# Raw rows of two units in the prologue, transfers on three queues, and a shared correction of units 0 and 1

**Profile.** The page is one execution under the profiler, slowest core; times in us unless marked ns, Lnnn a source line. Parts: engine busy times, 40 slices in busy tenths (PEclk is TensorE's granted clock), DMA queues, the critical chain, the costliest instruction groups (busy, mean ns, idle before and its releaser), DMA issues. The chain is left out here.

```text
span 805.4 us, 17662 instructions
## 1 busy us (share of the span) xinstructions
PE 731.3 (91%) x5701; PEld 503.2 (62%) x5701; DVE 617.6 (77%) x1549; ACT 514.7 (64%) x970; POOL 401.4 (50%) x684
## 2 busy tenths in 40 slices
PE   5437799999999999999999999999877879999995
PEld 3235466666666666666666666666435658988884
DVE  4835798899989998999899889989806575565565
ACT  4621377777777777777777777776663753445563
POOL 8346657765776577657766776672201820000004
PEclk9759799999999999999999999999997889999999
DMA  6568778777867887788688777875006000000001
GB/s 186 149 195 259 229 227 268 219 216 244 254 205 221 231 260 206 226 247 244 200 233 248 239 204 231 250 231 167 1 1 166 3 1 2 1 1 1 1 1 52
DMA packets 166857, 131.27 MB, mean 163 GB/s; under 512 B 13408, under 2 KB 156384, under 8 KB 166768
## 3 DMA queue, kind: packets, MB, share of 16 engines
q1 hardware_dynamic: 165936, 129.68, 54.2%
q0 software_dynamic: 256, 0.33, 0.2%
q10 hardware_dynamic: 576, 0.13, 0.1%
HBM read 89.02 MB, written 40.83 MB: 161 GB/s over the span
## 5 line engine op out<-in xcount | busy, mean ns | idle before, releaser
L842 ACT ACTIVATE probs<-tps 128x512 f32<-128x512 f32 x512 | 278.4, 597 | 118.3 <-PE tps L740 97.3
L925 DVE TENSOR_REDUCE st<-nat 128x1 f32<-128x640 f32 (+1 forms) x256 | 217.9, 851 | 0.0
L657 POOL TENSOR_SCALAR fix<-cmask,raw 128x128 f32<-128x128 f32 x248 | 95.4, 403 | 159.0 <-ACT raw L864 159.0
L921 DVE CUSTOM_DVE_ANT_0 near<-nat,skew 128x384 f32<-128x384 f32 (+1 forms) x256 | 132.4, 517 | 53.8 <-PE nat L705 31.1
L692 PE MATMUL nat<-kst,qst 126*128 126x192 bf16 (+7 forms) x1056 | 156.0, 271 | 10.3 <-DMA pskew<-skew_ring 7.0
L661 POOL TENSOR_TENSOR raw<-raw,fix 128x1024 f32<-128x1024 f32 x62 | 146.6, 2364 | 5.2
L733 PE MATMUL tps<-qst,kst 128*128 128x512 bf16 (+3 forms) x512 | 140.2, 306 | 1.6 <-ACT probs L842 0.9
L776 PE MATMUL pv<-probs,vst 128*32 128x512 f32 x1024 | 137.3, 608 | 0.8 <-ACT probs L842 0.8
L740 PE MATMUL tps<-ident,near 128*128 128x128 f32 x704 | 129.0, 275 | 0.0
L692 PEld LDWEIGHTS nat<-kst,qst 126*128 126x128 bf16 x1056 | 78.9, 97 | 67.8 <-issue 38.2
L1417 DVE SCALAR_TENSOR_TENSOR hg<-pf,b,h3b 128x512 f32<-128x512 f32 x64 | 47.7, 747 | 65.4 <-ACT h3b L1298 60.1
(11 more groups left out here) (190 smaller groups left out, 1024.0 us busy)
## 6 DMA issues: line engine op xcount, KB each, us to landing
skew_ring<-raw SPq DMA_DIRECT2D x64, 512.0 KB, 4.1
skew<-skew_ring SPq DMA_DIRECT2D x32, 1024.0 KB, 6.4
pskew<-skew_ring SPq DMA_DIRECT2D x64, 512.0 KB, 6.0
kst<-kparts SPq DMA_DIRECT2D x32, 96.0 KB
skew_ring<-zeros SPq DMA_DIRECT2D x1, 2048.0 KB
kst<-kparts SPq DMA_DIRECT2D x32, 64.0 KB
qparts<-probs SPq DMA_DIRECT2D x6, 256.0 KB, 3.2
kparts<-probs SPq DMA_DIRECT2D x6, 256.0 KB, 4.2
```

The costliest lines, as they stand in the source:

```text
L657: last = nc.gpsimd.tensor_scalar(fix[:, t, :], mask[:], r[:, kind, t, col:col + 1], 0.0, ALU.mult, ALU.add)
L842: nc.scalar.activation(probs[:, n, :], tps[n % 2][:], ACT.Exp, scale=SCALE).then_inc(exp_done, 1)
L921: nc.vector.tensor_tensor_reduce(out=near[u % 2][:, t, x0:x1], in0=nat[t % 2][:, 0:hi - lo], in1=skew[u % 2][:, t, x0:x1], scale=1.0, scal ...
L925: nc.vector.reduce_max(st[:, t, 1:2], nat[t % 2][:, hi - lo:T], AX_X).then_inc(far_done, 1)
```

**Old kernel.**

| | before |
|---|---|
| time, median of 3 (lowest to highest) | 804.41 us (804.16 to 806.56) |
| the profiled execution: time / span | 807.13 us / 805.4 us |
| TensorE (PE) busy | 731.3 us, 91% |
| VectorE (DVE) busy | 617.6 us, 77% |
| ScalarE (ACT) busy | 514.7 us, 64% |
| GpSimd (POOL) busy | 401.4 us, 50% |

**Reference program.**

```python
Q, K, V = (_heads(x @ W.T + b) for ...)
rel = jnp.arange(t)[None, :] - jnp.arange(t)[:, None]
rel_pos = jnp.clip(rel + 64, 0, 127)
p2c_pos = jnp.clip(-rel + 64, 0, 127)
scores = jnp.einsum('bhqd,bhkd->bhqk', Q, K) * scale
c2p = take_along_axis(einsum('bhqd,shd->bhqs', Q, pos_key) * scale, rel_pos)
p2c = take_along_axis(einsum('bhkd,shd->bhks', K, pos_query) * scale, p2c_pos)
probs = softmax(scores + c2p + swapaxes(p2c))
x = layernorm(x + (probs @ V) @ Wo.T + bo)
x = layernorm(x + moe_top2(x))
```

**Patch.** The prologue computes the positional table ahead of Q and K, and its sync queue loads the raw rows of units 0 and 1. GpSimd issues half of the table's K rows and the constant rows. ScalarE issues the unit loads of units 0 and 1 and the stores of batch 1's parts, at the start of slot 0. VectorE takes over clears from GpSimd and corrects kind 0 of units 0 and 1, while GpSimd corrects kind 1 of both. The warm-up has 96 products in place of 80.

```diff
-WARM_UP = 80
+WARM_UP = 96
...
+def store_parts(queue, scr, keep, which, b):
+
+    parts = split_parts(keep)[1]
+    for part in range(3):
+        dst = bass.AP(scr[("qparts", "kparts")[which]], (b * H * 3 + part) * DK * T,
+                      [[3 * DK * T, H], [T, DK], [1, T]])
+        queue.dma_start(dst, parts[which][:, part, b * T:(b + 1) * T]).then_inc(keep["parts_stored"][b], 16)
...
-        CHUNKS = [(0, 0), (1, 0), (0, 1), (2, 0), (1, 1)]
+        CHUNKS = [(0, 0), (1, 0), (0, 1), (1, 1), (2, 0)]
...
         @block.sync   # prologue
-            store_chunk(0)
-
             sp.wait_ge(pos_split, 1)
             for part in range(3):
                 sp.dma_start(scr["tab"][part], posparts[:, part, :]).then_inc(tab_out, 16)
-            store_chunk(1)
+            for c in range(2):
+                sp.wait_ge(split, c + 1)
+                store_parts(sp, scr, keep, c, 0)
             sp.wait_ge(tab_out, 48)
             sp.wait_ge(padded, PADS)
-            table_rows(sp, 0, K_ORDER, stored)
+            table_rows(sp, 0, K_ORDER, range(3), stored)
 
             sp.wait_ge(keep["parts_stored"][0], 16 * 6)
-            load_parts(sp, scr["qparts"], 0, Q_ORDER, keep["rawq"][0], keep["raw_in"][0])
-            load_parts(sp, scr["kparts"], 0, K_ORDER, keep["rawk"][0], keep["raw_in"][0])
-            store_chunk(2)
-            store_chunk(3)
-            store_chunk(4)
-
-            sp.wait_ge(rows_set, 4)
-            for dst in (keep["kst"][B_R:B_R + 6, :, 0, :], keep["kst"][B_L:B_L + 6, :, 1, :],
-                        keep["qst"][BASE_ROWS:ONES_ROWS, :, :]):
-                rows = dst.shape[0]
-                sp.dma_start(dst, zrow[0:rows, :].unsqueeze(1).to_broadcast([rows, 4, T])).then_inc(keep["rows_in"], 16)
-
-            sp.wait_ge(stored, 16 * (1 + 6))
+            for u in range(2):
+                load_parts(sp, scr["qparts"], u, Q_ORDER, keep["rawq"][u], keep["raw_in"][u])
+                load_parts(sp, scr["kparts"], u, K_ORDER, keep["rawk"][u], keep["raw_in"][u])
+
+            sp.wait_ge(stored, 16 * (1 + 3))
...
         @block.scalar   # attention
             for s in slots():
+                if s == 0:
+
+                    act.wait_ge(keep["parts_stored"][0], 16 * 6)
+                    act.wait_ge(keep["far_stored"], 16)
+                    for u in range(EARLY):
+                        unit_loads(act, u)
+                    for which in range(2):
+                        store_parts(act, scr, keep, which, 1)
...
         @block.vector   # attention
+            for i in range(2):
+                for c in (0, NEAR - HALF):
+                    nc.vector.memset(skew[i][:, :, c:c + HALF], 0.0).then_inc(zeroed, 1)
+                for c in (0, HALF + NT // 2 * 2 * S):
+                    nc.vector.memset(pskew[i][:, :, c:c + HALF], 0.0).then_inc(zeroed, 1)
...
+            for u in range(EARLY):
+                v.wait_ge(raw_copied, 4 * u + 2)
+                if u >= 1:
+                    v.wait_ge(rel_early, u)
+                r, tmp = raw[u], near[1][:, :, 0:S]
                 for t in range(NT):
-                    last = nc.vector.tensor_scalar(tmp[:, t, :], mask[:], r[:, kind, t, col:col + 1], None, ALU.mult)
+                    last = nc.vector.tensor_scalar(tmp[:, t, :], keep["cmask"][:], r[:, 0, t, S - 1:S], None, ALU.mult)
                 last.then_inc(fix_early, 1)
-                v.wait_ge(fix_early, kind + 1)
-                nc.vector.tensor_tensor(r[:, kind], r[:, kind], tmp, ALU.subtract).then_inc(rel_early, 1)
-            v.wait_ge(rel_early, 2)
+                v.wait_ge(fix_early, u + 1)
+                nc.vector.tensor_tensor(r[:, 0], r[:, 0], tmp, ALU.subtract).then_inc(rel_early, 1)
+            v.wait_ge(rel_early, EARLY)
```

More of the change, by code:

```diff
@@ L58, in load_parts, with split_parts @@
                                                          [[T, parts * DK]] + sides + [[1, T]])).then_inc(done, 16)
+def split_parts(keep):
+    room = keep["probs"][:].rearrange("p n q -> p (n q)").bitcast(BF16)
+    return room, [room[:, w * 3 * B * T:(w + 1) * 3 * B * T].rearrange("p (k t) -> p k t", k=3) for w in range(2)]
+def store_parts(queue, scr, keep, which, b):
[4 more added lines that the diff above has]
+        queue.dma_start(dst, parts[which][:, part, b * T:(b + 1) * T]).then_inc(keep["parts_stored"][b], 16)
 def prologue(nc, a, scr, keep):
@@ L81, in prologue @@
         rest = sb("rest", [P, 3, T])
-        room = keep["probs"][:].rearrange("p n q -> p (n q)").bitcast(BF16)
-        parts = [room[:, w * 3 * B * T:(w + 1) * 3 * B * T].rearrange("p (k t) -> p k t", k=3) for w in range(2)]
+        room, parts = split_parts(keep)
         pos = sb("pos", [P, 2, S])
@@ L109, in prologue, with table_rows @@
         block = ctx.enter_context(nc.Block())
-        CHUNKS = [(0, 0), (1, 0), (0, 1), (2, 0), (1, 1)]
-        W_T, QK0, POS, QK1, FAR_AT, V_AT, STEPS = 4, 6, 10, 11, 15, 17, 21
+        CHUNKS = [(0, 0), (1, 0), (0, 1), (1, 1), (2, 0)]
+        FAR_CHUNK = 4
+        W_T, POS, QK0, QK1, FAR_AT, V_AT, STEPS = 4, 6, 7, 11, 15, 17, 21
         PADS = 10
-        def table_rows(queue, which, order, done):
-            for r, part in enumerate(order):
+        def table_rows(queue, which, order, rows, done):
+            for r in rows:
+                part = order[r]
                 src = bass.AP(scr["tab"], part * P * 2 * S + which * S, [[2 * S, DK], [DK * 2 * S, H], [1, S]])
@@ L227, in _ @@
             pool.wait_ge(padded, PADS)
-            table_rows(pool, 1, Q_ORDER, tab_in)
-            pool.wait_ge(tab_in, 16 * 6)
+            table_rows(pool, 1, Q_ORDER, range(6), tab_in)
+            table_rows(pool, 0, K_ORDER, range(3, 6), tab_in)
+            pool.wait_ge(rows_set, 4)
+            for dst in (keep["kst"][B_R:B_R + 6, :, 0, :], keep["kst"][B_L:B_L + 6, :, 1, :],
+                        keep["qst"][BASE_ROWS:ONES_ROWS, :, :]):
+                rows = dst.shape[0]
+                pool.dma_start(dst, zrow[0:rows, :].unsqueeze(1).to_broadcast([rows, 4, T])).then_inc(keep["rows_in"], 16)
+            pool.wait_ge(split, FAR_CHUNK + 1)
+            pool.dma_start(scr["far"][:], farparts).then_inc(keep["far_stored"], 16)
+            pool.wait_ge(tab_in, 16 * 9)
         @block.tensor
@@ L268, in project @@
                         step += 1
-            pe.wait_ge(copied, QK0)
-            project(0)
+            pe.wait_ge(copied, POS)
             o = bank()
@@ L275, in _ @@
             step += 1
+            project(0)
             project(1)
@@ L324, in evacuate @@
                 elif step < FAR_AT:
-                    bb, i = (0, step - QK0) if step < POS else (1, step - QK1)
+                    bb, i = (0, step - QK0) if step < QK1 else (1, step - QK1)
                     which, g = i // 2, 2 * bb + i % 2
@@ L342, in second @@
                 nc.scalar.activation(chunk_part(*CHUNKS[c], 1), rest[:, c % 3, :], ACT.Copy).then_inc(second_part, 1)
-            for step in range(QK0):
+            for step in range(POS):
                 evacuate(step)
             act.wait_ge(b_in, 64)
-            evacuate(6)
+            evacuate(POS)
             evacuate(7)
+            evacuate(8)
             first(0)
-            evacuate(8)
             evacuate(9)
+            evacuate(10)
             first(1)
-            evacuate(POS)
             second(0)
@@ L356, in _ @@
             evacuate(12)
+            second(1)
             first(2)
-            second(1)
             evacuate(13)
             evacuate(14)
+            first(3)
             second(2)
+            second(3)
             evacuate(15)
             evacuate(16)
-            first(3)
             first(4)
-            second(3)
             second(4)
@@ L404, in _ @@
                     nc.vector.memset(x.bitcast(F32), 0.0).then_inc(padded, 1)
-            rest_of(0)
-            rest_of(1)
             v.wait_ge(copied, POS + 1)
@@ L416, in _ @@
             last.then_inc(ends_set, 1)
-            third(0)
             step(nc.vector.tensor_copy(posparts[:, 0, :], posrel[:]))
             rest_parts(posrel[:], posrest[:], [posparts[:, i, :] for i in range(3)], pos_split)
+            rest_of(0)
+            rest_of(1)
+            third(0)
             third(1)
@@ L423, in _ @@
             third(2)
+            third(3)
             rest_of(4)
-            third(3)
             third(4)
@@ L514, in unit, with unit_loads @@
             return 0 <= u < UNITS
+        EARLY = SLOTS_BEFORE
         def rel_count(u, kind):
-            return 2 * (u - 1) + kind + 1
+            return u + 1 if u < EARLY else EARLY + 2 * (u - EARLY) + kind + 1
+        def unit_loads(queue, u):
+            i = u % 4
+            done = unit_in[i]
+            load_parts(queue, scr["qparts"], u, Q_ORDER, qst[i], done)
+            load_parts(queue, scr["kparts"], u, K_ORDER, kst[i], done)
+            for kind, dst in enumerate((qst[i][A_L:A_L + 3], qst[i][A_R:A_R + 3], kst[i][B_L:B_L + 3, 0],
```

(44 more changed lines are left out.)

**Estimate beforehand.** The prediction took TensorE to bound the middle, with change only ahead of unit 2, where it waits for transfers. Prologue 7 us, way to first product no gain, unit 1's wait 0 to 2 us: 797 us, range 793.5 to 801.5.

**After the run.** Change in run time: +1.2%.

| | before | changed |
|---|---|---|
| time, median (lowest to highest) | 804.28 us (803.07 to 806.56), 4 runs | 815.12 us (813.95 to 817.59), 4 runs |
| ratio, 95% interval | | 1.0123 (1.0100 to 1.0145) |
| the profiled execution: time / span | 807.13 / 805.4 us | 815.01 / 813.3 us |

A forecast was written before the change was run, and what follows sets the result against it.

The forecast's parts named there:

- The prologue was to end near 39.5 us, 7 us earlier: End of the prologue: sync queue finishes near 37 to 38 us, VectorE then starts attention near 39.5, 7 us earlier.
- the 6.4 us foreseen: Sync queue in the prologue: unit 1's raw rows come in, taken at the 3.2 us that unit 0's took.
- From the boundary to the first product 20 to 22 us, no gain: From attention's start to unit 0's first product: 20 to 22 us against 21.5 before, so no gain.
- the three costs: Before unit 0's first product: VectorE's added clears, GpSimd's slower pass, batch 1's stores meeting the skewed loads; no sizes.
- two gains: Before unit 0's first product: two corrections run side by side, ring stores no longer queue behind unit loads; no sizes.
- Unit 1's wait was to go: Ahead of unit 1: TensorE's 7.0 us wait and the half clock behind it should go; 0 to 2 us credited.
- unit 2 to become the place of the wait: Ahead of unit 2: the wait and low clock move here, since it needs GpSimd's last correction, a store and a load.
- an untouched distance: From unit 0's first product to GpSimd's last correction for unit 2: 14.8 us, taken as unchanged.
- The strongest way to the other side: ScalarE's 26 transfers and batch 1's stores delay unit 0's loads and skewed reads some 9 us: 806 us; slower 0.04.
- The steady units and the feed-forward stage keep their times: Middle of the kernel: TensorE has almost no idle time and the diff changes nothing there, so times stay.

**Why the prediction was wrong.**

The forecast was 797 us; the changed kernel took 815.12 us against 804.28, a ratio of 1.0123. The main cause is that the moved work meets other work in time, on the transfer engines and between VectorE and GpSimd. The forecast's gain, a prologue 7 us shorter, did not come (it became 0.65 us longer), in the main since GpSimd's two clears held VectorE's conversions of the positional table. The loss over the kernel before lies in two stages: from the start of attention to unit 0's first product 28.0 us instead of 21.5, and slot 1 (from unit 1's to unit 2's first product) 18.9 us instead of 13.9, less 2.4 us won in slot 0.

Three edits show this, each made alone. Batch 1's 1.5 MB of stores started in the same microsecond as the load of unit 0's skewed rows; issued later, they left the first product at 23.5 us after the start of attention (the boundary, in what follows) and the time at 811.8 us. With slot 1's subtractions on ScalarE, out of GpSimd's way, slot 1 took 15.8 us and the kernel 812.0 us. With GpSimd's two clears on VectorE attention started 4.75 us earlier and the kernel took 809.4 us. All three together took 806.7 us, 9.2 us nearer to the kernel before; but there an earlier start of attention, by 4.6 us against the kernel before, pays for 2.1 us on the way to the first product and 4.9 us in slot 1 that are still lost.

1. **The prologue was to end near 39.5 us, 7 us earlier: wrong, it ended at 47.05 us instead of 46.40. This is the step that cost the forecast most.** It counted which transfers leave the sync queue, expected that queue to finish near 37 to 38 and VectorE's last additions to set the end. VectorE did end at 41.7 us, but the queue ended at 46.5. The forecast took VectorE's work as unchanged when moved. But the positional table now comes while GpSimd clears `qst`, and two conversions of 0.29 us took 3.1 us each, ending with the clears. With those clears on VectorE the conversions took 0.29 us and attention started at 42.3 us. That is 4.75 of the 7.55 us that were missing. A wait was left out as well. Batch 0's K parts were issued by 32.5 us, yet the raw loads waited for them until 39.8, from 36.9 on with the queue free; behind three small GpSimd transfers over 6, 6 and 4 partitions they land 3 us later, and with these moved the raw loads began at 36.5 us (though the boundary did not come earlier, 49.45 us). The raw loads of both units then took 6.7 us of the queue, near the 6.4 us foreseen.

2. **From the boundary to the first product 20 to 22 us, no gain: wrong, 28.0 us.** The forecast named the three costs, VectorE's clears, a slower GpSimd pass and batch 1's stores, and set them off against two gains, none of the five with a size. The stores weighed 4.5 us: 28.0 us fell to 23.5 with the stores later and to 23.4 with them in the prologue. The correction on VectorE was later, too (one of its multiplications, otherwise 0.3 us, lasted from 52.8 to 55.2 us, until GpSimd's subtraction of 2.4 us had ended), so that the skewed rows were requested 15.7 us after the boundary instead of 12.9. But putting the clears and corrections back changed the way only to 27.7 us, and on top of moved stores not at all (23.5). With the request back at 12.7 to 12.8 us the rows took that much longer to land: that cost was hidden behind the transfers. The last 2 us over the kernel before were in every kernel that started unit 1's ring stores right behind unit 0's loads; this was not isolated.

3. **Unit 1's wait was to go, unit 2 to become the place of the wait at an untouched distance, for a gain of 0 to 2 us: half right.** Unit 1's wait of 7.0 us went, and slot 0 was 2.4 us shorter; it was not shorter by the full wait because TensorE began cold (first products at half clock after standing 12.7 us) and waited 2.4 us for unit 2's raw rows. Slot 1 lost 5.05 us, which the forecast did not have at all. Slot 1 now runs while GpSimd still corrects units 2 and 3. Two pairs of VectorE's subtractions took 2.1 and 2.8 us, TensorE stood 2.2 and 2.0 us behind them, and its granted clock was 0.5 (the 1.2 GHz level) from 94 to 104 us. In the kernel before the wait had hidden this. With the subtractions on ScalarE slot 1 took 15.8 us.
   The distance was not untouched either. Unit 2's raw rows now stand behind unit 1's ring stores on the sync queue, and GpSimd's last correction of unit 2 ended 18.8 us after unit 0's first product, not 14.8. Four microseconds earlier it would have been over before slot 1's first subtractions (an estimate from these rows; no run loads those rows ahead of the ring stores). That unit 2 sets a floor is seen only when the other losses are gone: with all three edits TensorE stood idle 5.0 us ahead of it, and its first product came 32.1 us after unit 0's, before 30.1. In three kernels with a shorter slot 1 (15.2 to 15.8 us) it came 29.4 to 29.6 us after, and TensorE did not stand idle ahead of it.

4. **The strongest way to the other side, stores and unit loads that delay the skewed rows by some 9 us, more than the boundary gains, for 806 us; slower had a chance of 0.04: the right mechanism, given too small a chance.** The delay of the first product was 6.5 us, less than the 9 us named, and 4.5 of it were the stores. The time came out 9 us above the 806 because the boundary gained nothing to pay for it, and slot 1 came on top.

5. **The steady units and the feed-forward stage keep their times: right.** From unit 3's first product to the last unit's it is 448.0 us before and 448.3 us after, and from the last unit's row maximum to the end 225.0 and 223.4 us.

What stays open: in the kernel with all three edits, the 4.9 us that slot 1 still takes over before (the skewed rows of unit 2 landed up to 8.8 us after their request, 6.7 us with the subtractions on ScalarE alone); the 2 us in point 2; what unit 2's raw rows ahead of the ring stores, or a warm-up that ends at the first product, would give, which no run tries; and how much of slot 1's loss is GpSimd's hold on VectorE itself and how much the half clock behind it (e.g. with the subtractions on ScalarE three tiles still ran at the half clock).

**What to carry to other kernels.**

When work of VectorE is moved in time, look what GpSimd does in the new place: a conversion or multiplication of 0.3 us can last as long as the GpSimd instruction beside it, and a slower stage may be hiding such a meeting behind its wait. A transfer moved off one queue to another has not left the transfer engines: put bulk stores where no load that ends a wait is under way, and read the share of the transfer engines there first. Removing a wait of one unit is worth no more than the distance to the next unit's own chain, and a reordered queue can lengthen that distance: here from 14.8 to 18.8 us.

**What the runs showed of the hardware.**

- A GpSimd clear held VectorE's conversion: 3.07 and 3.10 us instead of 0.29, ending with the clear. A GpSimd subtraction of 2.35 to 2.39 us held VectorE's multiplication by a scalar and its subtraction of a maximum in the same way. VectorE's clears of 1.76 us ran at 10.1 and 12.4 us beside GpSimd's clear of 6.9 us without being held, in the kernel with the clears moved.
- The queue that issues pays when the transfer engines are full: two ring stores took 7.21 us to issue at a share of 0.9 to 1.1, 3.59 us with batch 1's stores moved away (the share was still 1.06 from 64 to 68 us), and 1.0 us in the kernel before at a share of 0.3.
- Three GpSimd transfers over 6, 6 and 4 partitions, 128 KB in all, delayed the landing of a 128-partition store on another queue by 3 us (the loads that wait for it began at 39.8 us, and at 36.5 us with the three moved), while the engines' mean share was only 0.17 to 0.49 from 36 to 40 us. The Trainium skill (DMA: Bandwidth & Descriptors, section "Issuing engines are not separate DMA queues") says that transfers issued by any engine run on the same 16 DMA engines and interleave; the runs agree, with these 3 us and the 4.5 us of batch 1's stores.
- Warm-up products that ended too soon did not help here: 96 of them ended at 62.4 us, the granted clock fell from 1.0 at 64 to 66 us to 0.5 at 68 us, and unit 0 began at 75.05 us at half clock; in the kernel before 80 of them ended at 68.0 us, just at the first product, which ran at full clock.
